# Fused cross-attention and mixture-of-experts kernel: six fp32r operand buffers moved by 16 or 32 bytes within a partition

**Profile.** The page is one execution under the profiler, slowest core; times in us unless marked ns, Lnnn a source line. Parts: engine busy times, 40 slices in busy tenths (PEclk is TensorE's granted clock), DMA queues, the critical chain, the costliest instruction groups (busy, mean ns, idle before and its releaser), DMA issues.

```text
span 124.3 us, 2784 instructions
## 1 busy us (share of the span) xinstructions
PE 116.6 (94%) x894; PEld 108.1 (87%) x894; DVE 95.4 (77%) x412; ACT 83.5 (67%) x208; POOL 73.5 (59%) x91
## 2 busy tenths in 40 slices
PE   6987995899999999999999999999999999999990
PEld 3633663799999999999999999999999999999990
DVE  0088898989999989999997899999857239622581
ACT  4288798799996795498857955985546454556500
POOL 2089998759899725646694356476843444844400
PEclk9999999999999999999999999999999999999999
DMA  1999969999993000020000000200000002000002
GB/s 55 198 343 405 374 146 217 224 285 160 191 203 74 4 0 0 3 90 3 0 0 0 5 0 3 84 3 5 0 0 0 5 3 81 3 0 5 0 0 84
DMA packets 3488, 10.12 MB, mean 81 GB/s; under 512 B 432, under 2 KB 976, under 8 KB 3472
## 3 DMA queue, kind: packets, MB, share of 16 engines
q0 software_dynamic: 1584, 5.77, 20.5%
q1 hardware_dynamic: 1888, 4.16, 10.3%
HBM read 8.81 MB, written 1.05 MB: 79 GB/s over the span
## 4 chain that ended last, share of the span: by engine, by line
PE 82%; DVE 9%; POOL 3%; issue 2%; ACT 1%; DVEq 0%
PE p_h L470 37%; PE p_y L492 35%; PE p_y L376 2%; DVE acc L1119 2%; PE p_g L423 2%; DVE top L938 1%; PE p_a L401 1%; POOL w_lo L695 1%; PE p_s L360 1%; PE p_x L413 1%; POOL rstd L680 1%; PE p_s L444 1%; PE p_g L431 1%; ACT act_waste L561 1%; DVE above L898 1%
## 5 line engine op out<-in xcount | busy, mean ns | idle before, releaser
L716 POOL TENSOR_TENSOR h_lo<-h_act,h_hi 128x512 fp32r<-128x512 f32 x31 | 40.2, 1299 | 30.4 <-ACT h_hi L601 26.8
L593 ACT ACTIVATE h_act<-p_h,small_sb 128x256 f32<-128x256 f32 x64 | 26.7, 469 | 23.6 <-PE p_h L470 23.4
L470 PE MATMUL p_h<-xt_hi,w_hi 128*128 128x256 f32 x128 | 33.0, 281 | 0.1
L1119 DVE SCALAR_TENSOR_TENSOR acc<-p_y,comb,acc 128x256 f32<-128x256 f32 x55 | 23.9, 475 | 11.9 <-PE p_y L492 11.5
L470 PE MATMUL p_h<-xt_hi,w_lo 128*128 128x256 f32 x128 | 32.8, 279 | 0.0
L492 PE MATMUL p_y<-w_hi,h_hi 128*128 128x256 f32 x126 | 25.7, 285 | 0.0
L470 PE MATMUL p_h<-xt_lo,w_hi 128*128 128x256 f32 x128 | 25.3, 280 | 0.0
L492 PE MATMUL p_y<-w_lo,h_hi 128*128 128x256 f32 x126 | 25.0, 279 | 0.0
L492 PE MATMUL p_y<-w_hi,h_lo 128*128 128x256 f32 x126 | 25.0, 280 | 0.0
L470 PEld LDWEIGHTS p_h<-xt_hi,w_hi 128*128 128x128 f32 x128 | 24.0, 188 | 0.4 <-issue 0.4
L470 PEld LDWEIGHTS p_h<-xt_hi,w_lo 128*128 128x128 f32 x128 | 24.1, 188 | 0.0
(11 more groups left out here) (148 smaller groups left out, 191.4 us busy)
## 6 DMA issues: line engine op xcount, KB each, us to landing
w_lo<-w POOLq DMA_DIRECT2D x6, 512.0 KB, 5.9
w_hi<-w POOLq DMA_DIRECT2D x5, 512.0 KB, 7.8
w_sb<-w SPq DMA_DIRECT2D x3, 512.0 KB, 6.4
x_sb<-x SPq DMA_DIRECT2D x1, 768.0 KB, 9.5
out<-acc SPq DMA_DIRECT2D x3, 256.0 KB, 2.5
x_sb<-x SPq DMA_DIRECT2D x1, 256.0 KB, 4.6
out<-acc SPq DMA_DIRECT2D x2, 128.0 KB, 2.0
attn_sb<-attn SPq DMA_DIRECT2D x1, 192.0 KB, 5.2
```

The lines of the kernel that those rows point to most:

```text
L470: last = nc.tensor.matmul(tiled(p_h[s % 2])[:, c, :], w_[:, e, 0, k, c * P:(c + 1) * P], v[:, b % 2, k, :], start=n == 0, stop=n == len(pr ...
L593: last = nc.scalar.activation(h_act[:, s % 2, c], tiled(p_h[s % 2])[:, c, :], ACT.Gelu, bias=b1_sb[:, e, c:c + 1])
L716: nc.gpsimd.tensor_tensor(h_lo[:, s % (LAG + 1)], h_act[:, s % 2], h_hi[:, s % (LAG + 1)], ALU.subtract).then_inc(h_lo_ready, 1)
L1119: last = nc.vector.scalar_tensor_tensor(acc[:, b % 2, t], tiled(y_bank(s, t))[:, t, :], comb[:, b, t, e:e + 1], so_far, ALU.mult, ALU.add)
```

**Starting point.**

- median of three runs: 126.23 us
- the profiled execution's own time: 126.11 us
- its span in the profile: 124.3 us
- TensorE matmul (PE) busy: 116.6 us, 94%
- TensorE weight load (PEld) busy: 108.1 us, 87%
- VectorE / ScalarE / GpSimd busy: 95.4 / 83.5 / 73.5 us
- share of PE in the chain that ended last: 82%
- granted TensorE clock, from 0 to 125 us: 1.00 throughout

**Task.**

```python
x = x + attention_term(ctx_512, _layernorm(x), ...)
xn = _layernorm(x).reshape(-1, H)
...
h = jnp.einsum('th,ehi->eti', xn, fc1_w) + fc1_b[:, None, :]     # up
h = jax.nn.gelu(h, approximate=False)
y = jnp.einsum('eti,eih->eth', h, fc2_w) + fc2_b[:, None, :]     # down
out = jnp.einsum('eth,te->th', y, combine)
```

**Change tried.** A helper `sb_behind` takes a buffer that is longer by 4 or 8 words of 4 bytes and hands out the part behind those words, in the shape that the buffer had. Six buffers are taken through it. No instruction is added or taken away, and every shape and stride stays.

```diff
+        def sb_behind(name, words, shape):
+
+            held = sb(name, [P, words + prod(shape[1:])], F32R)[:, words:]
+            dims = " ".join(f"d{i}" for i in range(1, len(shape)))
+            return held.rearrange(f"p ({dims}) -> p {dims}", **{f"d{i}": shape[i] for i in range(1, len(shape))})
...
-        w_hi = sb("w_hi", [P, EXPERTS, 2, CH, HID], F32R)
-        w_lo = sb("w_lo", [P, EXPERTS, 2, CH, HID], F32R)
+        w_hi = sb_behind("w_hi", 4, [P, EXPERTS, 2, CH, HID])
+        w_lo = sb_behind("w_lo", 4, [P, EXPERTS, 2, CH, HID])
...
-        xt_hi = sb("xt_hi", [P, 2, CH, N], F32R)
-        xt_lo = sb("xt_lo", [P, 2, CH, N], F32R)
+        xt_hi = sb_behind("xt_hi", 8, [P, 2, CH, N])
+        xt_lo = sb_behind("xt_lo", 8, [P, 2, CH, N])
...
-        h_hi = sb("h_hi", [P, LAG + 1, CH, N], F32R)
-        h_lo = sb("h_lo", [P, LAG + 1, CH, N], F32R)
+        h_hi = sb_behind("h_hi", 4, [P, LAG + 1, CH, N])
+        h_lo = sb_behind("h_lo", 4, [P, LAG + 1, CH, N])
```

More of the change, by code:

```diff
@@ L9 @@
 from contextlib import ExitStack
-from math import erf, exp, pi
+from math import erf, exp, pi, prod
 from concourse import mybir
```

**Estimate beforehand.** The prediction took TensorE's stream of expert products as the bound. With instructions, shapes and waits unchanged, minus 0 to 0.3 us at the matmuls and perhaps a little for DMA writes, 126.2 - 0.2 = 126.0 us, range 122.5 to 127.8.

**Outcome.** Run time stayed within half a per cent, up by 0.42%.

The changed kernel takes 126.53 us (median of 14 runs) against 126.01 us of the kernel before (14 runs): ratio 1.0042, 95% interval 1.0022 to 1.0062. It is a little slower, by about 0.5 us. The profiled execution took 126.43 us, its span is 124.6 us (before 124.3), the granted TensorE clock is 1.00 as before.

What follows compares the result with a forecast made beforehand.

Steps and rivals of the forecast that it cites:

- TensorE's stream is the bound, and nothing else can set the end: Steady work: only the pace of the 768 expert matmuls, or weights landing too late, can move the time.
- a clash of operands would show as a difference between the phases: Expert matmuls: equal rests modulo 64 should slow down against up; both run at 117 to 118 ns, arguing against a gain.
- 0 to 0.3 us: Down matmuls: the most a clash could cost before, 32 x 0.01 us, and so the gain expected from the change.
- the way to slower: Expert matmuls: starts at 16 or 48 need one more memory line per read, 3.5 us, 129.7 us; slower by over 2% 0.13.
- the whole 11 ns above 106.7: Expert matmuls: way to faster, all the loss per matmul is a clash the new rests remove, 118 us; over 2% faster 0.22.
- DMA writes to the new starts cost little: Weight transfers: writes to starts that are only multiples of 16 add perhaps a little; no size given.
- the time stays within 2%: Whole kernel: time within 2% of the kernel before, chance 0.65.

**Why the prediction was right in its bounds and wrong in its direction.**

**Main cause.** The change moves the starts of the operands that TensorE reads, and the pace of the expert matmuls depends on those starts: `up` went from 117.20 to 118.16 ns a matmul and `down` from 117.63 to 117.92, which over 384 each is 0.48 of the measured 0.52 us (126.01 to 126.53 us, ratio 1.0042, 1.0022 to 1.0062). Two things in the starts matter:

- *The distance between the operands.* The change's longer buffers also push xt and h away from w; by the declared sizes the distances within a product grow by 48 to 160 bytes. With 64 unused bytes between w and the buffers behind it, all rests modulo 64 as before, the kernel took 127.54 us against 126.12; with 128 bytes 125.27 against 125.99; with 512 bytes 125.97 against 126.00. With the 64 bytes ahead of w instead, so that all six move together, it took 126.08 against 125.99, at 117.20 ns a matmul in `up`, exactly that of before. The kernels with 64 bytes behind w and with 64 bytes ahead of it differ in the place of w alone, which after the start-up only TensorE reads. The gaps were as long while GpSimd or ScalarE ran nothing as while they ran (119.7 ns in `up` with 64 bytes behind w), and `down` was slower without VectorE too (119.2 ns against 117.9), so other engines are an unlikely cause.
- *The start itself, below 64 bytes.* With all six operands 16 bytes on and their distances kept modulo 2048, the kernel took 126.80 us against 126.00 (ratio 1.0072, 1.0045 to 1.0099). The distances did grow by multiples of 2048 bytes, which was not tried alone; 512 bytes were neutral.

How the 0.52 us split between the two is not settled. The changed kernel with each of the six another 16 bytes on, its distances kept and w and h at rests of 0 and 32 again, took 126.24 us against 126.00, which leaves less than half of the loss, but the interval (1.0004 to 1.0061) is too wide to say more. Nor do parts add up: with w alone taken through the helper the kernel lost 0.47%, with xt alone 0.86%, with h alone nothing that is clear of noise, and with all together 0.42%. No part is clean, as each longer buffer also pushes on those behind it, and a phase's pace depends on more than its own operands: `down` ran at 118.74 and at 119.33 ns in two kernels in which w and h lay at the same bytes. What inside the reads makes the difference stays open.

**That TensorE's stream is the bound, and nothing else can set the end: right.** After 20 us TensorE waited once, for 1.3 us where it was 1.6. The chain is not quite only expert products, as the prediction had it: from 55 to 70 us they are 93% of it, and the rest is TensorE's transposes and small products. In all the kernels that were tried the time followed the pace, within 0.3 us. Examples: with 64 bytes behind w a matmul takes 2.45 ns more in `up` and 1.70 more in `down`, 384 x (2.45 + 1.70) ns = 1.6 us, and 1.42 us were measured; with 128 bytes it is 384 x (0.63 - 2.55) ns = -0.74 us, and -0.72 measured.

**That a clash of operands would show as a difference between the phases, and so there is next to none: this step failed.** The prediction compared rests modulo 64, found `up` and `down` differently placed and equally fast, and concluded that placement is worth "0 to 0.3 us", as a gain; a cost of the new starts was left out of the sum and stood only as the way to slower. But 64 bytes is the wrong ruler: a displacement that leaves every rest modulo 64 alone moved the pace of `down` from 117.63 ns to 119.33 (64 bytes) and to 115.08 (128 bytes). That both phases stood at 117 ns at one placement didn't show that placement has no effect. The term was a gain of up to 0.3 us and measured a loss of 0.5 us.

The Trainium skill, "SBUF — State Buffer", section "Who interferes with whom", gives TensorE two independent read ports, one for the moving operand and one for weight loads, and says that only the port pair shared by VectorE and GpSimd causes contention. By that rule no contention would slow TensorE's reads wherever w lies; the traces show that the place of w matters all the same, with 117.20 against 119.65 ns a matmul in `up` for two kernels that differ in it alone.

**That starts at 16 or 48 cost something: right in kind, mis-sized.** It was the way to slower, at 4.5 ns a matmul and 3.5 us. Shifting all six operands by 16 bytes cost 0.99 ns in `up` and 0.51 in `down`, and 0.80 us in all, less than a quarter. Whether it comes from more lines of memory for each read, as the prediction had it, no run shows.

**That the new rests could give back the whole 11 ns above 106.7: did not happen.** No layout tried came below a mean of 115.08 ns in either phase. The Trainium skill, "TensorE: Matmul & The Clock Gate", section "Back-to-back issue gap", puts the isolated gap at N / 2.4 + 2.5 ns, which for 256 columns is an estimate of 109.2 ns. In no run here does the mean pace of a phase reach it; by that estimate some 6 ns stay unexplained even in the best one.

**That DMA writes to the new starts cost little: right.** Median landing of the weight transfers went from 5.9 to 6.0 us and from 7.8 to 7.6 us, and no matmul waited for them after 20 us, which is before the first expert product starts.

**That the time stays within 2%: right,** and 126.53 us lies inside the range of 122.5 to 127.8; the small step itself went the other way, +0.52 us where -0.2 was expected. That the total came so near owes something to luck: the reasoning held placement to be worth next to nothing, while placements of the same program spread over 2.3 us.

**What to carry to other kernels.**

When TensorE streams back to back and is the bound, the byte starts of its operands can be worth a per cent, though no instruction changes: here layouts of the same program ran from 125.27 to 127.54 us. Try a few spacers of 64 and 128 bytes between the loaded and the streaming operand and measure. Where all six operands were moved by 16 bytes and their distances kept modulo 2048, the kernel lost 0.7%; nothing here speaks for starts that are only multiples of 16. Beware that adding or resizing any buffer between them rolls the same dice. An experiment that offsets buffers must hold the distances between the others, or put a plain spacer beside it as a control, before it credits the offset.

**What the runs showed of the hardware that was not expected.**

- The pace of a stream of fp32r matmuls (256 columns, a new 128 x 128 load for each) lay between 115.08 and 119.65 ns by the place of the buffers alone, at a granted clock of 1.00.
- Moving all operands by 64 bytes together gave the gaps of before, place by place in the group of twelve, and so did 512 bytes between w and the rest (117.17 and 117.62 ns). The pace is thus a fixed pattern of the layout and not noise. It doesn't follow what the other engines do either: in the kernel with 64 bytes behind w the four quarters of the stream have `up` at 119.6 to 119.7 ns, though VectorE is busy for 22.9 of 25 us in the first and 12.3 of 24 us in the last.
- The gap after a matmul depends on more than its own two operands. With only h moved, `up`, which does not read h, kept its mean (117.29 ns) but not its pattern: 119.6 ns after the first of the twelve instead of 117.8, and 118.3 after the second instead of 116.8.
- With 128 bytes behind w the gaps from the sixth matmul of `down` on settle at 113.5 to 113.8 ns, after 120.1 for the first.
- Moving all operands by 16 bytes (and multiples of 2048) was not neutral (+0.7%). What in the reads causes either effect was not tried; only fp32r operands and starts at multiples of 16 were.
